# A two-layer transformer kernel: the weighing moved inside the steps of two attention stages, and another opening of the last stage

## What was changed

It changes three things. In the main attention's half step, the weighing stands after the first test instead of after the second score and second test. In the last stage, the weighing of the step before stands between the first tests and the second score instead of at the step's end. At the opening of the last stage, each of the first projections waits for its own matrix and bias, VectorE scales only the query bias before it clears rows, and tests of the first head stand between the projections; the matmuls for the output bias come later.

```diff
-    HALF_STEP = "scores", "test", "scores", "test", "weigh", "test", "test"
+    HALF_STEP = "scores", "test", "weigh", "test", "scores", "test", "test"
...
-        N_WEIGHTS = 18
+        N_WEIGHTS = 12
...
                 load_xT(0, 0)
+                for n in "qkv":
+                    sp.dma_start(w[n][:, 0, :, :], halves(d[f"l1_{NAMES[0]}_w{n}"])).then_inc(first_in[n], 16)
+                    sp.dma_start(bias[n][:, 0, :], d[f"l1_{NAMES[0]}_bias_{n}"]).then_inc(first_in[n], 16)
                 for a, name in enumerate(NAMES):
-                    for n in "qkv":
+                    for n in "qkv" if a == 1 else "":
...
                         for x in tests[:split]:
                             do_test(n, before, *x)
+                        if s > 0:
+                            g, u = divmod(s - 1, BLOCK)
+                            parts = [(g, u)] * (not now.tail) + [((g - 1) % MH, u + BLOCK)] * (not (now.first and g == 0))
+                            weigh((s, n * MH + g), parts, plan.exps(now, s - 1)[1])
+                        elif not now.first:
+                            weigh((s, n * MH - 1), [(MH - 1, BLOCK - 1), (MH - 2, ST - 1)], plan.units_before(n))
                         if old:
                             scores((h - 1) % MH, t + BLOCK)
                         for x in tests[split:]:
...
                         for x in beside_weighing:
                             do_test(n, before, *x)
-                        if s > 0:
...
+                counts["unit"], counts["test"] = Count(0), Count(0)
+                pe.wait_ge(xT_in, 16)
+                tests = list(plans[0].first_tests)
+                for unit in Packed.FIRST_UNITS:
+                    pe.wait_ge(first_in[unit[0]], 32)
+                    project(0, *unit)
+                    if unit == ("v", 0):
+                        pe.wait_ge(rows_cleared, 1)
+                    if unit in Packed.FIRST_UNITS[2:]:
+                        for x in tests[:4]:
+                            do_test(0, 0, *x)
+                        tests = tests[4:]
 
                 pe.wait_ge(weights_in, 16 * N_WEIGHTS)
...
                 last.then_inc(bias_done, 1)
+                for x in tests:
+                    do_test(0, 0, *x)
                 pe.wait_ge(const_ready, 1)
-                counts["unit"], counts["test"] = Count(0), Count(0)
-                pe.wait_ge(xT_in, 16)
-                for unit in Packed.FIRST_UNITS:
-                    project(0, *unit)
-                for x in plans[0].first_tests:
-                    do_test(0, 0, *x)
...
-                act.wait_ge(const_ready, 1)
+                act.wait_ge(scale_ready, 1)
+                act.wait_ge(rows_cleared, 1)
...
-                pool.wait_ge(weights_in, 16 * N_WEIGHTS)
+                pool.wait_ge(rows_cleared, 1)
...
+                dve.wait_ge(first_in["q"], 32)
+                dve.tensor_scalar(bias["q"][:, 0, :], bias["q"][:, 0, :], SCALE, None, ALU.mult).then_inc(scale_ready, 1)
                 for h in range(MH):
...
-                dve.drain()
+                dve.drain().then_inc(rows_cleared, 1)
+                counts["test"] = Count(0)
+                high_parts(0, 2)
+                high_parts(1, 2)
+                for x in plans[0].first_tests[:16]:
+                    do_test(0, None, *x)
                 dve.wait_ge(weights_in, 16 * N_WEIGHTS)
-                dve.tensor_scalar(bias["q"][:, :, :], bias["q"][:, :, :], SCALE, None, ALU.mult)
+                dve.tensor_scalar(bias["q"][:, 1, :], bias["q"][:, 1, :], SCALE, None, ALU.mult)
...
-                counts["test"] = Count(0)
-                high_parts(0, 2)
-                high_parts(1, 2)
-                for x in plans[0].first_tests:
+                for x in plans[0].first_tests[16:]:
```

More of the change, by code:

```diff
@@ L2284, in packed_attentions @@
         acc = m.psum("acc", SEQ)
+        first_in = {n: m.sem(f"first_{n}_in") for n in "qkv"}
         weights_in = m.sem("weights_in")
+        rows_cleared = m.sem("rows_cleared")
+        scale_ready = m.sem("scale_ready")
         const_ready = m.sem("const_ready")
```

## The program it belongs to

```python
def _mha(xq, xkv, Win, bi, Wout, bout, nh):
    ...
    scores = jnp.einsum('bhqd,bhkd->bhqk', q, k) / jnp.sqrt(jnp.asarray(hd, q.dtype))
    probs = jax.nn.softmax(scores, axis=-1)
    ctx = jnp.einsum('bhqk,bhkd->bhqd', probs, v)
    return ctx.transpose(0, 2, 1, 3).reshape(b, sq, h) @ Wout + bout

def _forward(...):
    ...
    scores = scores * mod.transpose(0, 2, 1)[..., None]
    probs = jax.nn.softmax(scores, axis=-1)
    ctx = jnp.einsum('bhqk,bhkd->bhqd', probs, v).transpose(0, 2, 1, 3).reshape(b, s, h)
    causal_ctx = _mha(hidden_states, hidden_states, ca_Win, ca_bin, ca_Wout, ca_bout, CAUSAL_HEADS)
    ctx = ctx * (1.0 - CAUSAL_W) + causal_ctx * CAUSAL_W
    meta_ctx = _mha(ctx, ctx, mc_Win, mc_bin, mc_Wout, mc_bout, META_HEADS)
    ctx = ctx * (1.0 - META_W) + meta_ctx * META_W
    return ctx @ Wo + bo
```

## The kernel as it stood

| | |
|---|---|
| time, median of 3 | 3467.93 us |
| profiled execution, own time | 3471.76 us |
| its span | 3470.1 us |
| TensorE (PE) busy | 2941.2 us, 85% |
| VectorE (DVE) busy | 2351.7 us, 68% |
| ScalarE (ACT) busy | 1394.2 us, 40% |
| GpSimd (POOL) busy | 765.0 us, 22% |
| PE busy in 2500 to 2900 us (last stage), per 100 us | 94.82, 93.38, 93.43, 97.30 us |

### Profiler output for the unedited kernel

One profiled execution on the slowest core, in us unless ns is written; L12 is line 12 of the kernel. 1 busy time (PEld: TensorE's weight loads), 2 busy tenths in 40 slices (PEclk: granted clock), 3 DMA queues, 4 the chain that ended last, 5 costly groups with the idle time before them and its releaser, 6 DMA issues. The chain is left out here.

```text
span 3470.1 us, 44593 instructions
## 1 busy us (share of the span) xinstructions
PE 2941.2 (85%) x14696; PEld 1665.3 (48%) x14697; DVE 2351.7 (68%) x3834; ACT 1394.2 (40%) x1627; POOL 765.0 (22%) x493
## 2 busy tenths in 40 slices
PE   7723899767999987998998999995999999988986
PEld 4412688656999982222232222222444444444543
DVE  5558466466766756777776777754777777777683
ACT  1100233223555531455555555572444344433331
POOL 2210355402444442011011101001211122212120
PEclk9965899857999996899999999997999999999998
DMA  3110344352323223430332232102011011101011
GB/s 115 52 64 0 78 97 107 56 193 68 79 63 64 59 32 80 68 65 25 61 66 46 43 65 46 29 17 60 5 35 47 7 47 47 53 17 56 7 47 61
DMA packets 123748, 193.18 MB, mean 56 GB/s; under 512 B 36509, under 2 KB 86578, under 8 KB 117168
## 3 DMA queue, kind: packets, MB, share of 16 engines
q1 hardware_dynamic: 96848, 156.66, 17.3%
q0 software_dynamic: 26752, 34.64, 6.1%
HBM read 128.51 MB, written 61.08 MB: 55 GB/s over the span
## 5 line engine op out<-in xcount | busy, mean ns | idle before, releaser
L2063 DVE TENSOR_REDUCE main_neg_max_half<-main_test 128x1 f32<-128x512 f32 x1024 | 652.7, 686 | 216.6 <-PE main_test L1879 211.9
L1985 ACT ACTIVATE main_probs<-main_score 128x1024 f32<-128x1024 f32 x512 | 503.2, 1023 | 364.8 <-PE main_score L1889 364.0
L1879 PE MATMUL main_test<-main_k_stack,main_q_stack 96*128 96x512 bf16 x1024 | 382.0, 408 | 65.9 <-DVE main_neg_max_half L2063 38.1
L2585 ACT ACTIVATE packed_probs<-packed_score 128x1024 f32<-128x1024 f32 x256 | 262.6, 1026 | 396.9 <-PE packed_score L2465 393.9
L2704 DVE TENSOR_REDUCE packed_neg_max_half<-packed_test 128x1 f32<-128x512 f32 x512 | 333.0, 686 | 95.4 <-PE packed_test L2446 91.0
L1889 PE MATMUL main_score<-main_q_stack,main_k_stack 98*128 98x512 bf16 x1024 | 316.3, 392 | 21.4 <-ACT main_mod L1969 6.0
L1879 PEld LDWEIGHTS main_test<-main_k_stack,main_q_stack 96*128 96x128 bf16 x1024 | 83.8, 98 | 477.2 <-DVE main_neg_max_half L2063 449.4
L1901 PE MATMUL main_acc<-main_probs,main_v 128*32 128x512 f32 x2048 | 280.7, 621 | 4.7 <-DVE main_context L2047 4.4
L2477 PE MATMUL packed_acc<-packed_probs,packed_v 128*64 128x512 f32 x1024 | 262.7, 620 | 0.0
L2446 PE MATMUL packed_test<-packed_k_a,packed_q_a 128*128 128x512 f32 x512 | 209.6, 451 | 56.1 <-DVE packed_neg_max_half L2704 45.8
L2649 POOL TENSOR_TENSOR packed_q_a<-packed_raw_q,packed_q_a 64x1024 fp32r<-64x1024 f32 x32 | 76.4, 2387 | 662.6 <-DVE packed_k_a L2701 616.4
(11 more groups left out here) (399 smaller groups left out, 6144.5 us busy)
## 6 DMA issues: line engine op xcount, KB each, us to landing
keep_ffn_w_raw<-in_l_w SPq DMA_DIRECT2D x16, 1024.0 KB, 7.1
keep_ffn_w_raw<-in_l_w SPq DMA_DIRECT2D x24, 512.0 KB, 4.5
main_q_stack<-scratch_q_parts SPq DMA_DIRECT2D x42, 256.0 KB, 8.7
main_k_stack<-scratch_k_parts SPq DMA_DIRECT2D x42, 256.0 KB, 9.4
packed_rden<-scratch_rden SPq DMA_DIRECT2D x32, 256.0 KB, 3.5
scratch_q_parts<-main_parts SPq DMA_DIRECT2D x8, 768.0 KB, 3.8
scratch_k_parts<-main_parts SPq DMA_DIRECT2D x8, 768.0 KB, 6.1
scratch_xn<-linattn_xn SPq DMA_DIRECT2D x4, 1024.0 KB, 6.6
```

Of the source, the lines that this page charges most:

```text
L1879: pe.matmul(take_test()[:, :], q_stack[0:STACK, h, t * P:(t + 1) * P], k_stack[0:STACK, h, chunk_at(chunk)], start=True, stop=True).then_i ...
L1985: act.activation(probs[t % 2][j][:, :], take_unit()[:, :], ACT.Exp).then_inc(unit_used, 1)
L2063: dve.tensor_reduce(neg_max_half[:, x // QC, x % QC:x % QC + 1], take_test()[:, :], AX.X, ALU.max, negate=True).then_inc(test_used, 1)
L2585: act.activation(probs[h % 2][t % RING][:, :], take_unit()[:, :], ACT.Exp).then_inc(unit_used, 1)
```

## Measured

Run time went up by 1.8%.

| | before | after |
|---|---|---|
| time, median | 3468.82 us (4 runs, 3465.56 to 3473.97) | 3532.38 us (4 runs, 3529.05 to 3532.71) |
| ratio | | 1.0175, 95% interval 1.0161 to 1.0189 |
| span of the profiled execution | 3470.1 us | 3531.0 us |

The kernel is slower by 63.6 us between the medians, by about 61 us at the measured ratio. The page of the profile says where to look. These are its engine line, the granted clock by slices, and three groups of instructions (busy, mean ns of one | idle before them, releaser).

A forecast was written before the change was run, and what follows sets the result against it. The prediction took a loop of TensorE matmuls and VectorE maxima with two test buffers to bound both attention stages. It summed 3468 + 9 (main attention) + 10 (last stage) - 5 (opening) = 3482 us, range 3452 to 3504.

The forecast's parts named there:

- the loop is as long as before: Both attention stages: weighing still once between two tests, third test after it still awaits the first's maximum; length unchanged.
- "stay": Last stage: heads without projections are VectorE's and keep their time.
- +10 us: Last stage: net some +0.4 us in each of the 24 heads that carry projections.
- the test waits that it repays: Last stage: the second test pair, 0.91 us where the first took 0.62, loses its wait in steps 1 and 2.
- The context copy: Last stage: context copy comes after ScalarE's two copies; the next weighing, reached sooner, waits for it, 0.9 us a head.
- The repayment: Last stage: second test pair loses its wait in steps 1 and 2 (0.91 us, where the first took 0.62).
- the +0.4 us forecast: Last stage: net cost per head with projections, longer wait for the context copy less the lost test waits.
- +9 us forecast: Main attention: weighing waits longer for the accumulator's copy at changes of group, about +0.6 us at 15 changes.
- -5 us forecast: Last stage's opening: ScalarE begins only about 3 us sooner; with tests between projections, -5 us.

## Afterwards

### Why the prediction was wrong

It forecast 3482 us, and the kernel took 3532.38 us, outside the range of 3452 to 3504. The direction was right; the size was not, and the part that made most of it was not in the sum.

**The main cause.** In the last stage VectorE does two sums, 1.21 and 1.22 us at the place looked at, behind the tests (the matmuls of raw scores that it reduces to maxima) of three steps in four. The weighing (`probs` times the values) at the step's end, 1.87 us from its start to the next matmul, used to run beside them. Moved behind the first tests, it leaves TensorE with tests and a transpose of the maxima that need VectorE while it is still summing, and with two test buffers the third test must wait. Putting the weighing back alone, with the new main attention and the new opening left in, gave 3469.87 us, ratio 1.0003 to the kernel before. Keeping it in the middle but letting at most two tests stand ahead of it gave 3501.14 us, 31.2 us less than the change; weighing ahead of the transpose as well gave 3487.19 us, another 14.0 us less.

**The step that failed: "the loop is as long as before", and heads without projections "stay".** For the last stage's loop the sum had +10 us, the wait for the context copy (ScalarE's copy of a finished head's `acc`) less the test waits that it repays; from the first context copy to the last it grew by 70.1 us. The prediction saw that the weighing stands once between two tests in either order, and took the order of the loop for its length. In the main attention that holds: in the half step looked at VectorE has four maxima and no sums, and idles 0.61 us after, 0.63 before. In the last stage it does not, since VectorE's sums stand at one fixed place, behind the last test of the step. The prediction does not mention the sums, and so did not put them in time beside the weighing. Nor did it count the tests: steps with an output matmul beside the four maxima have three ahead of the weighing. The stretch between two context copies that holds such a step went from 37.44 to 42.53 us, and the heads without projections, which were to stay, from 26.77 to 29.65.

**The clock was left out.** In the worst stretch, after a wait of 2.66 us with TensorE idle, the granted clock was 0.51, the level of 1.2 GHz, for the next 6 us, and the weighing took 3.68 us instead of 1.94. There this came to some 2.6 us, more than the 2.1 us by which the wait had grown. Over the whole stretch between the first and the last context copy the mean granted clock went from 0.98 to 0.96; by the trace's clock the lower level held for 34 us before and 89 after. An estimate from these: 55 us more at half the clock cost at most some 27 of the 70 us. The Trainium skill, "TensorE: Matmul & The Clock Gate", section "HAM oscillation — how this bites in real kernels", describes waits for DMA after which the next tile starts at the low clock, over and over in a loop; the trace agrees in part (3.68 against 1.94 us), with a wait for VectorE in place of the DMA, and not behind every such wait.

**The context copy: right, and small.** It was to make the next weighing wait 0.9 us a head; the trace shows 0.78 us in a typical head and 13.2 us in all. The repayment was seen too: the second pair of tests takes 0.62 us where it took 0.91. In the two stretches of the turn looked at that the waits behind the sums leave nearly alone, the time grew by 0.54 and 0.38 us, close to the +0.4 us forecast. The forecast counted 24 heads with projections; with 7 turns that project and 3 such heads in each it is 21, which makes the term +8 and not +10 us and changes nothing else.

**The main attention: +9 us forecast, none seen.** The longer wait for the context copy is there (1.43 us after, 0.78 before), but the trace has a wait at 5 changes of group and not at 15, and in total it rose only from 4.4 to 7.1 us. TensorE's waits for exponentials rose as well, from 0.3 to 9.6 us, and against both its waits for ScalarE's copies of the projections fell from 15.9 to 1.2 us. From the first sigmoid to the last context copy the stage took 1025.3 us, against 1028.3 before; in the other four traces with the new order it took 1019 to 1027. With the weighing of the last stage put back, which leaves this order in, the kernel was within 0.2% of the one before.

**The opening: -5 us forecast, about +6 measured.** From the stage's first load to its first context copy the run with the weighing put back took 118.4 us, the kernel before 112.5. ScalarE was to begin about 3 us sooner, right behind VectorE's clearing of rows, which the forecast had ending near 2389 us as before. ScalarE does begin behind it, but before the change the clearing ended at 2385.06 us, 18.8 us after the stage's first load; now it waits for the query bias first and ends after 24.8 us, so ScalarE gains 0.6 us. And the first two projections fill both score buffers, so that the third waits 10.97 us and runs 5.92 us at a granted clock of 0.62 where it takes 3.62 later. That these waits make the whole 6 us was read from the trace and not tried by itself.

### What to carry to other kernels

When a long matmul is moved within a step, mark on the timeline what the other engines do while it runs where it stands now: it may be what hides their work, even if the new order has the same instructions in the same loop. Count the buffers against the instructions that now come ahead of it; here one test more than there are buffers came to a wait of 2.66 us. And price a new wait of TensorE with the matmuls behind it, since they may run at the lower clock.

### What the runs showed of the hardware that was not expected

A single wait of 2.66 us, in a stage where TensorE is busy 89% of the time, was followed by a granted clock of 0.51 for 6.16 us. Not every such wait is: in the kernel before, behind this wait of 2.71 us in a head 0, the granted clock was 1.00 for the next 6.16 us and the weighing took 1.94 us.

```profile
2671.18 1.10 PE L2446 MATMUL packed_test<-packed_k_a,packed_q_a 128*128 128x512 f32 x2 [2.71 <-DVE packed_neg_max_half L2704]
2672.22 1.94 PE L2477 MATMUL packed_acc<-packed_probs,packed_v 128*64 128x512 f32 x8
```

Among the some 125 weighings recorded whole in the last stage, 7 ran longer than 2.2 us before the change, 14 after it, 6 with at most two tests ahead of the weighing, and 4 with the transpose behind the weighing too. The lower clock thus comes and goes with the waits. It is no measure of the loss: with the transpose behind the weighing the lower level held for only 24 us between the first and the last context copy, less than the 34 us before, and that stretch was still 20 us longer. What the clock costs over the whole stage was not measured by itself.
